# State of a selective scan: from (sequence pair, state) by 256 channels to (channel half, state) by (8 sequences, 128 channels)

## The diff under test

The state's partitions become (channel half, state), its columns 8 sequences by 128 channels, in two SBUF halves of four sequences ("near" and "far") with semaphores of their own. A fill becomes 4 products of 128 columns for 8 of 64. A drive product holds the rows of two sequences, with zeros written once where the other sequence's data would stand, so it has 36 rows for 18. The read-out has 8 products of 128 columns for 4 of 256 in each step; its result is turned before the gate. Stores and loads of the scan's data are split by channel half, and the stores of dt now stand ahead of those of B and dt·x.

```diff
-PAIRS = NSEQ // 2
 DI = 256
 QD = 4
 FILLS = 32
 SUB = 4
 ROWS_K = PARTS * PARTS * 2
+SLOTS = 8
+SIDE = NSEQ // 2
...
-        STORES = 2 + 3 * TILES * PARTS
-
-        ap_scr = nc.dram_tensor("ap_scr", [PARTS, 2, DI, P], BF16).ap()
-        bp_scr = nc.dram_tensor("bp_scr", [SEQ // SUB, 2, 2, PARTS, 2, SUB, P], BF16).ap()
-        up_scr = nc.dram_tensor("up_scr", [SEQ // SUB, 2, 2, PARTS, 2, SUB, DI], BF16).ap()
-        dtp_scr = nc.dram_tensor("dtp_scr", [NCH, PARTS, 2, PAIRS, CH, DI], BF16).ap()
-        xd_scr = nc.dram_tensor("xd_scr", [NSEQ * SEQ, DI], F32).ap()
-        zs_scr = nc.dram_tensor("zs_scr", [NSEQ * SEQ, DI], F32).ap()
+        STORES = 2 + 2 * TILES * PARTS * 2
+        DT_STORES = TILES * PARTS * 2
+
+        ap_scr = nc.dram_tensor("ap_scr", [PARTS, HALVES, P, P], BF16).ap()
+        bp_scr = nc.dram_tensor("bp_scr", [SEQ // SUB, 2, 2, HALVES, PARTS, 2, SUB, P], BF16).ap()
+        up_scr = nc.dram_tensor("up_scr", [SEQ // SUB, 2, 2, HALVES, PARTS, 2, SUB, P], BF16).ap()
+        dtp_scr = nc.dram_tensor("dtp_scr", [NCH, PARTS, HALVES, NSEQ, CH, P], BF16).ap()
+        xd_scr = nc.dram_tensor("xd_scr", [P, HALVES, NSEQ, SEQ], F32).ap()
...
-        decay = [at("decay", [P, PAIRS, CH // 2, DI, 2], skip=q * PAIRS * CH * DI * 4) for q in range(2)]
-        a_stat = at("a_stat", [P, DI // QD, P], BF16)
-        dt_mov = at("dt_mov", [P, PAIRS * CH, DI // QD], BF16)
-        u_mov = at("u_mov", [P, 2, 2 * SUB, DI], BF16)
+        decay = [at("decay", [P, NSEQ, CH // 2, P, 2], skip=q * NSEQ * CH * P * 4) for q in range(2)]
+        a_stat = at("a_stat", [P, QUAD, P], BF16)
+        dt_mov = at("dt_mov", [P, NSEQ * CH, QUAD], BF16)
+        u_mov = at("u_mov", [P, 2, 2, 2 * SUB, P], BF16)
         b_stat = at("b_stat", [P, 2, 2 * SUB, P], BF16)
-        c_flat = at("c_stat", [P, CH * (P + 1)])
-        c_diag = c_flat.rearrange("p (t x) -> p t x", x=P + 1)[:, :, 0:P].rearrange("p t (a e) -> p t a e", e=QUAD)
-        c_raw = at("c_raw", [P, PAIRS, SEQ])
-        hstate = at("h", [P, 2, PAIRS, DI])
-        gated, gated_t = at("gated", [P, DI]), at("gated_t", [P, HALVES, P])
+
+        c_flat = at("c_stat", [P, 16 + SLOTS * (NSEQ * QUAD + 1)])
+        c_diag = c_flat[:, 16:].rearrange("p (t x) -> p t x", t=SLOTS)[:, :, 0:NSEQ * QUAD].rearrange("p t (a e) -> p t a e", e=QUAD)
+        c_raw = at("c_raw", [P, NSEQ, SEQ])
+        near = at("h", [P, 2, SIDE, P])
+        far_sb = at("h", [P, 2, SIDE, P], skip=2 * SIDE * P * 4)
...
-                for dd in range(8):
-                    m = pe.matmul(bank[:, f % 2, dd * 64:(dd + 1) * 64], a_stat[rows, kb * 8 + dd, :], dt_mov[rows, :, kb * 8 + dd],
-                                  start=True, stop=True)
+                for dd in range(4):
+                    dq = kb * 4 + dd
+                    m = pe.matmul(bank[:, f % 2, dd * P:(dd + 1) * P], a_stat[rows, dq, :], dt_mov[rows, :, dq], start=True, stop=True)
                 m.then_inc(ss["arg"], 1)
 
-            def drive(s_):
+            def drive(s_, rg, to, fresh):
 
                 sc, tq = divmod(s_, SUB)
-                if tq == 0:
-                    pe.wait_ge(ss[f"u_in{sc % 2}"], 16 * 6 * (sc // 2 + 1))
+                rows = slice(64 * rg, 64 * rg + 2 * ROWS_K)
+                for pp in range(2):
+                    m = pe.matmul(bank[:, to, pp * DI:(pp + 1) * DI].rearrange("p (s d) -> p s d", s=2), b_stat[rows, sc % 2, pp * SUB + tq, :],
+                                  u_mov[rows, sc % 2, :, pp * SUB + tq, :], start=fresh and pp == 0, stop=True, skip_group_check=True)
+                return m
+
+            def drive_near(s_):
+                if s_ % SUB == 0:
+                    pe.wait_ge(ss[f"u_in{s_ // SUB % 2}"], 16 * 12 * (s_ // SUB // 2 + 1))
                 if s_ >= 2:
-                    pe.wait_ge(ss["h"], 2 * (s_ - 1))
-                for pair in (0, 2, 1, 3):
-                    pg, pp = divmod(pair, 2)
-                    rows = slice(64 * pg, 64 * pg + ROWS_K)
-                    m = pe.matmul(bank[:, 2 + pg + 2 * (s_ % 2), pp * DI:(pp + 1) * DI], b_stat[rows, sc % 2, pp * SUB + tq, :],
-                                  u_mov[rows, sc % 2, pp * SUB + tq, :], start=True, stop=True)
-                m.then_inc(ss["b"], 1)
-
-            def read_out(s_):
+                    pe.wait_ge(ss["h_near"], s_ - 1)
+                drive(s_, 0, 2 + s_ % 2, True).then_inc(ss["b_near"], 1)
+
+            def drive_far(s_):
+
+                if s_ >= 2:
+                    pe.wait_ge(ss["h_far"], s_ - 1)
+                drive(s_, 1, 4 + s_ % 2, True).then_inc(ss["b_far"], 1)
+
+            def columns(s_, seq):
+                lo = 16 + QUAD * (s_ % SLOTS * NSEQ + seq) - 16 * (s_ // SLOTS % 2)
+                return c_flat[:, lo:lo + QUAD]
+
+            def read_out(s_, far_side):
 
                 c, tt = divmod(s_, CH)
-                pe.wait_ge(ss["h"], 2 * (s_ + 1))
-                if tt in (0, 8):
-                    pe.wait_ge(ss["cs"], 4 * c + 2 + 2 * (tt // 8))
-                if tt == 0 and c >= 2:
-                    pe.wait_ge(ss["t_norm"], c - 1)
-                for pair in range(PAIRS):
-                    lo = tt * P + pair * QUAD
-                    m = pe.matmul(bank[QUAD * pair:QUAD * (pair + 1), 6 + c % 2, 0:DI], c_flat[:, lo:lo + QUAD],
-                                  hstate[:, s_ % 2, pair, :], start=tt == 0, stop=tt == CH - 1, skip_group_check=True)
-                m.then_inc(ss["y"], 1)
+                if s_ % SUB == 0:
+                    pe.wait_ge(ss["cs"], 2 * (s_ // SUB + 1))
+                if far_side:
+                    pe.wait_ge(ss["h_far"], s_ + 1)
+                else:
+                    pe.wait_ge(ss["h_near"], s_ + 1)
+                    if tt == 0 and c >= 2:
+                        pe.wait_ge(ss["t_norm"], c - 1)
+                state = far_sb if far_side else near
+                for n in range(SIDE):
+
+                    m = pe.matmul(bank[QUAD * n:QUAD * (n + 1), 6 + c % 2, far_side * P:(far_side + 1) * P], columns(s_, SIDE * far_side + n),
+                                  state[:, s_ % 2, n, :], start=tt == 0 and not far_side, stop=tt == CH - 1, skip_group_check=True)
+                m.then_inc(ss["y_far" if far_side else "y_near"], 1)
...
+                due = range(fills_by(tt - 1) if tt else 0, fills_by(tt)) if c + 1 < NCH else ()
                 if s_ + 1 < SEQ:
-                    drive(s_ + 1)
+                    drive_near(s_ + 1)
+                    drive_far(s_ + 1)
                 if s_:
-                    read_out(s_ - 1)
-                if c + 1 < NCH:
-                    for k in range(fills_by(tt - 1) if tt else 0, fills_by(tt)):
-                        fill((c + 1) * FILLS + k)
-                if c and tt == 4:
+                    read_out(s_ - 1, 0)
+                    read_out(s_ - 1, 1)
+                for k in due[:1]:
+                    fill((c + 1) * FILLS + k)
...
+            def take_y(c):
+                act.wait_ge(ss["y_near"], CH * (c + 1))
+                act.wait_ge(ss["y_far"], CH * (c + 1))
                 if c:
-                    act.wait_ge(ss["proj"], c)
-                act.activation(gated_t[:, :, :], bank[:, 6 + c % 2, DI:2 * DI].rearrange("p (h d) -> p h d", h=HALVES), ACT.Copy)\
-                   .then_inc(ss["gt"], 1)
+                    act.wait_ge(ss["gt_psum"], c)
+                act.activation(y_sb[:, :, :], bank[:, 6 + c % 2, 0:DI].rearrange("p (n d) -> p n d", n=2), ACT.Copy).then_inc(ss["y_sb"], 1)
...
+            def readers(n):
+
+                slots = slice(SUB * (n % 2), SUB * (n % 2) + SUB)
+                for h in range(HALVES):
+                    rows = slice(h * N_STATE, (h + 1) * N_STATE)
+                    if n or h:
+                        pool.wait_ge(ss["cs"], 2 * n + h)
+                    pool.tensor_copy(c_diag[rows, slots, :, h * SLOTS], c_raw[rows, :, SUB * n:SUB * (n + 1)].rearrange("p a t -> p t a"))\
                         .then_inc(ss["cs"], 1)
...
+                of = decay[c % 2][:, :, tt // 2, :, tt % 2]
+                now, b = s_ % 2, (s_ + 1) % 2
                 if tt == 0:
                     dve.wait_ge(ss["decay"], FILLS * (c + 1))
                 if s_ >= 2:
-                    dve.wait_ge(ss["y"], s_ - 1)
-                for n in range(2):
-                    of = slice(2 * n, 2 * n + 2)
-                    if s_:
-                        dve.wait_ge(ss["h"], 2 * s_ - 1 + n)
-                    dve.tensor_tensor(hstate[:, s_ % 2, of, :], hstate[:, (s_ + 1) % 2, of, :], decay[c % 2][:, of, tt // 2, :, tt % 2], ALU.mult)\
-                       .then_inc(ss["ah"], 1)
-                dve.wait_ge(ss["b"], s_ + 1)
-                for n in range(2):
-                    of = slice(2 * n, 2 * n + 2)
-                    dve.wait_ge(ss["ah"], 2 * s_ + 1 + n)
-                    now = hstate[:, s_ % 2, of, :]
```

(148 more changed lines are left out.)

277 lines of the change are left out of this document (147 added, 130 removed).

## The computation

```python
xz = x @ W_in
x_ssm, z = jnp.split(xz, 2, axis=-1)
...
x_conv = jax.nn.silu(jnp.transpose(xc, (0, 2, 1)))
ssm = x_conv @ W_x
Bm = ssm[..., :d_state]
Cm = ssm[..., d_state:2 * d_state]
dt = jax.nn.softplus(ssm[..., -1:] + dt_bias)
A = -jnp.exp(A_log)
...
def step(h, inp):
    xt, Bt, Ct, dtt, det = inp
    ...
    A_bar = jnp.exp(A[None] * dtt[:, :, None])
    h = A_bar * h + dtt[:, :, None] * Bt[:, None, :] * xt[:, :, None]
    yt = jnp.einsum('bdn,bn->bd', h, Ct)
    return (h, yt)
...
y = y + D * x_conv
y = y * jax.nn.silu(z)
return y @ W_out
```

## Where the time went without the edit

| what | value |
| --- | --- |
| profiled execution, its own time | 2596.42 us |
| its span | 2594.5 us, 42156 instructions |
| TensorE matmul busy (PE) | 2170.8 us, 84% |
| weight loads (PEld) | 1453.2 us, 56% |
| VectorE (DVE) | 1466.8 us, 57% |
| ScalarE (ACT) | 917.7 us, 35% |
| decay products, line 1138 | 4096 of 283 ns, their weight loads 117 ns |
| state products and sums, lines 1435 and 1442 | 512 of 688 ns and 512 of 681 ns |
| read-out, line 1166 | 2048 of 634 ns |
| granted TensorE clock from 1500 to 2200 us | 0.50 |
| VectorE from 1600 to 2200 us | 476.34 us busy |

### Its profile

One profiled execution on the slowest core, in us unless ns is written; L12 is line 12 of the kernel. 1 busy time (PEld: TensorE's weight loads), 2 busy tenths in 40 slices (PEclk: granted clock), 3 DMA queues, 4 the chain that ended last, 5 costly groups with the idle time before them and its releaser, 6 DMA issues.

```text
span 2594.5 us, 42156 instructions
## 1 busy us (share of the span) xinstructions
PE 2170.8 (84%) x15732; PEld 1453.2 (56%) x15732; DVE 1466.8 (57%) x3752; ACT 917.7 (35%) x1505; POOL 197.4 (8%) x215
## 2 busy tenths in 40 slices
PE   2799967778765778999955399999999999969997
PEld 1577744445543555677733266666666666627775
DVE  5733356565664554233355277788778877873332
ACT  1444323334322333443323343333333333304331
POOL 0400000000000000000022200000000000000000
PEclk9899978778986777999977555555555555559998
DMA  6000022220003221000012421111111111120000
GB/s 230 1 1 0 1 54 54 53 50 5 1 22 66 54 53 44 1 0 0 1 56 77 99 41 38 34 34 34 38 34 34 34 38 34 27 80 1 0 0 16
DMA packets 174896, 93.34 MB, mean 36 GB/s; under 512 B 91824, under 2 KB 168544, under 8 KB 173920
## 3 DMA queue, kind: packets, MB, share of 16 engines
q1 hardware_dynamic: 173224, 91.09, 14.2%
q10 hardware_dynamic: 1536, 0.40, 0.1%
HBM read 68.09 MB, written 22.96 MB: 35 GB/s over the span
## 4 chain that ended last, share of the span: by engine, by line
PE 58%; issue 27%; DVE 7%; DMA 2%; SPq 2%; POOL 2%; ACT 1%; ACTq 0%; POOLq 0%; DVEq 0%
PE bank L1138 16%; PE bank L1166 9%; PE bank L815 9%; PE bank L798 9%; PE bank L1152 4%; DMA arena<-arena 1%; PE bank L1090 1%; PE bank L466 1%; DVE arena L490 1%; PE bank L522 1%; PE bank L567 1%; POOL rstd L261 1%; PE bank L1180 1%; DVE y L279 1%; SPq L1533 1%
## 5 line engine op out<-in xcount | busy, mean ns | idle before, releaser
L1138 PEld LDWEIGHTS bank<-arena 18*128 18x128 bf16 x4096 | 412.0, 117 | 240.5 <-ACT arena L1268 142.4
L1138 PE MATMUL bank<-arena 18*128 18x64 bf16 x4096 | 479.9, 283 | 50.8 <-DMA arena<-dtp_scr 47.0
L1268 ACT ACTIVATE arena<-bank 128x512 f32<-128x512 f32 x512 | 302.5, 597 | 500.8 <-PE bank L1138 500.8
L815 PEld LDWEIGHTS bank<-arena 128*128 128x128 f32 x3520 | 417.8, 196 | 57.7 <-issue 40.2
L1435 DVE TENSOR_TENSOR arena<-arena 128x512 f32<-128x512 f32 x512 | 331.3, 688 | 206.2 <-PE bank L1166 150.8
L815 PE MATMUL bank<-arena 128*128 128x128 f32 x3520 | 423.5, 280 | 16.5 <-DVE y L983 14.6
L798 PE MATMUL bank<-normed_t,arena 128*128 128x512 f32 x896 | 408.7, 605 | 7.3 <-DVE arena L926 4.4
L980 DVE SCALAR_TENSOR_TENSOR y<-bank,gates,y 128x128 f32<-128x128 f32 x480 | 135.2, 344 | 349.1 <-PE bank L815 347.3
L1442 DVE TENSOR_TENSOR arena<-bank,arena 128x512 f32<-128x512 f32 x512 | 327.7, 681 | 0.0
L1166 PE MATMUL bank<-arena 128*32 128x256 f32 x2048 | 276.9, 634 | 2.1 <-DVE arena L1442 2.1
L798 PEld LDWEIGHTS bank<-normed_t,arena 128*128 128x128 f32 x896 | 166.8, 194 | 188.6 <-issue 175.4
(11 more groups left out here) (266 smaller groups left out, 1980.2 us busy)
## 6 DMA issues: line engine op xcount, KB each, us to landing
arena<-q_scr SPq DMA_DIRECT2D x48, 192.0 KB
arena<-k_scr SPq DMA_DIRECT2D x48, 192.0 KB
arena<-dtp_scr SPq DMA_DIRECT2D x192, 48.0 KB
arena<-up_scr SPq DMA_DIRECT2D x128, 72.0 KB
arena<-bp_scr SPq DMA_DIRECT2D x256, 18.0 KB
arena<-in_f_up SPq DMA_DIRECT2D x2, 2048.0 KB
arena<-in_f_down SPq DMA_DIRECT2D x2, 2048.0 KB
q_scr<-arena SPq DMA_DIRECT2D x8, 384.0 KB, 2.6
```

What stands on the lines that cost most here:

```text
L815: m = pe.matmul(bank[:, 4 + i % 2, t_ * D:(t_ + 1) * D], hidden(k, i, f, slice(t_ * P, (t_ + 1) * P)), down[:, (h0 + f) * D:(h0 + f + 1) * ...
L1138: m = pe.matmul(bank[:, f % 2, dd * 64:(dd + 1) * 64], a_stat[rows, kb * 8 + dd, :], dt_mov[rows, :, kb * 8 + dd], start=True, stop=True)
L1268: act.activation(to, bank[:, f % 2, :].rearrange("p (d x u) -> p x d u", d=8, u=2), ACT.Exp).then_inc(ss["decay"], 1)
```

## A guess before measuring

The prediction took TensorE as the limit of the scan before and the DMA issue queue as the limit after. Sum: 2602 - 65 (scan) + 65 (stores ahead) - 7 (first fills) + 13 (queue and double-buffer coupling), about 2608 us, range 2548 to 2670.

## On the chip

The edit cost 6.8% of the run time.

The changed kernel takes 2776.43 us (median of four runs, 2769.95 to 2778.57) against 2599.05 us for the kernel before (median of four as well): a ratio of 1.0682, 95% interval 1.0648 to 1.0716. It is slower by 177 us, outside the predicted range.

A forecast was written before the change was run, and what follows sets the result against it.

The forecast's parts named there:

- a gain of 65 us in the scan: Scan loop: about 5 us gained in 14 of 16 chunks, some lost at its start, about 65 us in all.
- 65 us lost ahead of it: Ahead of the scan: four groups of doubled stores end near 1530, so the scan's loads open 65 us later than 1466.58.
- the queue of DMA issues: Scan loop: doubled issues in one queue, 48 drive, 12 dt and 2 row transfers, make about 46 us a chunk, the limit.
- what holds a decay product: Scan fills on TensorE: each of about 16 decay products a step is held by its weight load of some 0.10 us.
- The 13 us a chunk that TensorE was to gain: Scan fills: halving the number of decay products takes about 13 us a chunk off TensorE.
- The 46 us for a group's 72 stores: Ahead of the scan: 72 issues at 0.64 us make 46 us a group, over the 37 us between groups before.
- The 7 us that the first fills were to give back: First fills: they give back some 7 us of the time lost.
- VectorE's bound: Scan loop: VectorE, 1.29 us for two products and as much for two sums, would allow about 42 us a chunk.
- TensorE limited the kernel before: Scan loop before the change: TensorE is the limit, VectorE waits for its read-out, and a chunk lasts 51.9 us.
- The slower case that the forecast named: Scan: doubled issues land too late for the double buffers, TensorE waits for drive data every four steps; about 2660 us.

## Looking back

### Why the prediction was wrong

The forecast was 2608 us, with a gain of 65 us in the scan against 65 us lost ahead of it. Measured were a loss of 87 us in the scan and one of 96 us ahead of it. In the scan two bounds lie one on the other, both above the 51.9 us a chunk (16 steps) of before: the queue of DMA issues at 56.3 us and TensorE at about 54.7 us. Ahead of it the doubled stores are the cause: with 36 stores a group for 72 alone, 82 us come back.

**The step that failed: what holds a decay product.** The forecast read a row of 14 weight loads in 1.45 us as the cost of a load, 0.10 us, and let the change halve it, since it forms a fill from 4 products of 128 columns and not from 8 of 64. But the loads were waiting. With one edit to the kernel before, fills that read their dt values side by side and not 128 bytes apart (and so pair them with other rows of A), all 16 loads of two fills took 0.87 us, at most 0.054 us each, and the products 1.03 us, where two fills had reached ScalarE 0.88 us apart. The kernel took 2438.8 us, a ratio of 0.9392 (0.9361 to 0.9423) to the unedited one. So a fill was held by the columns that it streams. Read 128 bytes apart in the kernel before, or 64 bytes apart in the changed one, a column costs about 1.7 ns (512 columns in 0.86 to 0.88 us); side by side, in the changed kernel, eight products of 128 columns take 1.03 us and so at most 1.0 ns a column. The change leaves a fill at 512 strided columns: 0.88 us before, 0.86 us after. The 13 us a chunk that TensorE was to gain never were there.

The Trainium skill, page "Advanced Engine Details and Errata", section "SBUF Cachelines", says that SBUF is read at full rate only while following accesses hit the same 16-byte line, and that how far one may stride depends on the type; the Trainium skill's page "SBUF — State Buffer", section "Door 1: The DMA port swizzle", puts it at 8 bf16 values. This case agrees: at steps of 32 and of 64 values a column costs about 1.7 ns for at most 1.0 ns side by side; steps between 1 and 32 were not tried.

**A term that was too small: the queue of DMA issues.** The forecast saw that the doubled issues make the queue the limit, but put it at 46 us a chunk. It takes 56.3 us, with hardly a gap. Where the difference sits shows in the rows of the queue: three dt transfers take some 3.0 us for 2.30, the two row transfers 3.25 us for 1.3, and the drive issue that follows either of them 1.4 to 1.8 us for 0.75. All of these bring, or stand behind, transfers that the new layout cuts into more pieces, of 64 bytes each. Whether the size or the number of the pieces slows them was not tried.

Neither bound alone explains the scan. With 8 drive issues for 12 in every four steps the chunk fell to 54.75 us and the time by 22 us only, because TensorE, with the strided fills, needs that long itself. Reading side by side alone gave 5 us, within the spread, because the queue does not let TensorE go ahead: its wait for drive data grew from 17.7 to 191.1 us. The two edits together gave 169 us, and a chunk of 45.4 us.

That TensorE's own step grew from 2.88 to 3.38 us shows in the timelines: the next drive begins 1.82 us after the fills' start for 1.33 us. Before, drive products began before the last decay products had been loaded; now they begin when the fills end. A drive product has 36 rows for 18, which may bar the overlap; this was not tried.

**Ahead of the scan.** The 46 us for a group's 72 stores were right (1351.36 to 1397.65). But the forecast set them against the 37 us of a whole group and took the larger. Those 37 us were 23 us of stores and 14 us in which the queue all but stood still, and such a pause stayed: groups now follow each other after 58 us, because the work on the next dt stands on ScalarE behind a wait for the stores of the group before. That adds about 11 us twice. The first group's stores also begin 9 us later than before (1351.36 for 1342.68). The 7 us that the first fills were to give back did not come: from the first load of dt to the scan's start it takes 36.3 us for 34.9. With 36 stores a group, all else as changed (but the values in another order in DRAM), the scan starts 84 us earlier and the kernel takes 2694.59 us: 82 of the 177 us hang on the number and size of the stores.

**What held.** VectorE's bound was right: with it as the limit the scan lasts 666 us, 41.6 us a chunk, where the forecast had about 42 us. That TensorE limited the kernel before was right as well: it was busy for 789 of the 800 us from 1500 to 2300 us. The slower case that the forecast named, TensorE waiting for drive data every four steps, is not what happened: that wait was 17.7 of 800 us.

**The account.** With side-by-side reading, 8 drive issues for 12 and 36 stores for 72 the changed kernel takes 2516.54 us, 260 us less than without them. But the strided read was no cost of the change, since the kernel before had it, too. The old layout with side-by-side reading alone takes 2438.8 us, 78 us less, so the new layout shows no gain of its own. In the 2516.54 us the queue is still all but full, at 45.6 us a chunk, so what halved weight loads give without that bound is not shown. They could hardly have given more: VectorE, with as much work in both layouts, already held the old one at 41.6 us a chunk.

### What to carry to other kernels

A row of weight loads shows how long they lasted in the queue behind products, not what they cost; before counting on fewer of them, see whether the time of a group follows the number of loads or the number of streamed columns, and whether those columns lie side by side. Splitting a layout in two doubles the DMA issues, and a queue that was idle for almost half of the scan was full after that, with issues dearer than their count says where transfers broke into more and smaller pieces. Where stores and computing follow one another, a longer store is added to the pause and does not hide in it. Where two bounds lie within 2 us of one another, an edit to one of them shows almost nothing: take both away before judging either.

### What the runs showed of the hardware that was not expected

A weight load of 128 bf16 columns took at most 0.054 us at a granted clock of 0.50 once the products ahead of it were short, about half of what the kernel before seemed to show. TensorE read bf16 columns that lie 64 or 128 bytes apart at about 1.7 ns a column, where side by side a column took at most 1.0 ns, at the same clock. DMA issues that took 0.61 to 0.77 us in the kernel before took between 1.0 and 1.9 us in a chunk of the changed one where the transfer, or the one ahead of it, was cut into pieces of 64 bytes.
